# Token mix one slot early, six expert tiles ahead of the gates' transposes, and a new order of steps in a hybrid block

## The diff under test

- The step a_mix of attention A (VectorE forms the four mixed inputs) leaves the list of its layer and becomes the last list of the slot before.
- The expert layer runs six first-layer tiles, not four, ahead of the transposes of the gates, and each later pair of tiles follows the expert that is three ahead of its own; the softmax stands after two tiles. The bank uses of the gates' transposes and of the bias move accordingly.
- The steps of attention A, of the setup and all merged orders are new.
- In the norm of queries and keys the factor 1/C moves out of the power: one GpSimd operation (ms) goes, and a VectorE operation multiplies as well as adds.

```diff
--- before.py
+++ after.py
@@ -69,14 +69,14 @@
 
 
 STEPS_M, STEPS_N = ["m_stats", "m_xhat", "m_xT"], ["n_stats", "n_xhat", "n_xT"]
-STEPS_A = ["a_mix", "a_proj", "a_norm", "a_scale", "a_qkT", "a_kst", "a_q0", "a_klev0", "a_q1", "a_klev1", "a_qp2", "a_ks",
-           "a_prod0", "a_lev0", "a_u", "a_z0", "a_zero", "a_klev2", "a_prod1", "a_cp0", "a_cp1", "a_state", "a_prod2", "a_qp3",
-           "a_klev3", "a_prod3", "a_lev2", "a_r0", "a_z1", "a_klev4", "a_cp2", "a_lag0", "a_qp4", "a_cp3", "a_r1", "a_lag1",
-           "a_ylag1", "a_lev4", "a_cp4", "a_r2", "a_lag2", "a_ylag2", "a_qst", "a_den", "a_rden", "a_y", "a_ylag3", "a_gr",
+STEPS_A = ["a_mix", "a_proj", "a_norm", "a_scale", "a_qkT", "a_kst", "a_klev0", "a_q0", "a_q1", "a_ks", "a_prod0", "a_prod1",
+           "a_prod2", "a_u", "a_klev1", "a_state", "a_lev0", "a_zero", "a_r0", "a_klev2", "a_klev3", "a_cp0", "a_lag0", "a_qp2",
+           "a_klev4", "a_qp3", "a_qst", "a_z0", "a_cp1", "a_r1", "a_z1", "a_prod3", "a_lag1", "a_qp4", "a_lev2", "a_cp2",
+           "a_r2", "a_cp3", "a_ylag1", "a_lev4", "a_lag2", "a_ylag2", "a_cp4", "a_ylag3", "a_den", "a_rden", "a_y", "a_gr",
            "a_att", "a_out"]
-STEPS_F = ["f_stats", "f_xhat", "f_xT", "f_logits", "f_softmax", "f_tile0", "f_choose", "f_tile1", "f_tile2", "f_tile3", "f_gT"]
+STEPS_F = ["f_stats", "f_xhat", "f_xT", "f_logits", "f_tile0", "f_tile1", "f_softmax", "f_tile2", "f_tile3", "f_choose", "f_tile4", "f_tile5", "f_gT"]
 for _e in range(E):
-    STEPS_F += [f"f_moe{_e}"] + ([f"f_tile{2 * _e + 4}", f"f_tile{2 * _e + 5}"] if 2 * _e + 4 < NT else []) + (["f_bias"] if _e == 0 else [])
+    STEPS_F += [f"f_moe{_e}"] + (["f_bias"] if _e == 0 else []) + ([f"f_tile{2 * _e + HBUF}", f"f_tile{2 * _e + HBUF + 1}"] if 2 * _e + HBUF < NT else [])
 STEPS_B = ["b_qk0"] + [f"b_v{n}" for n in range(4)] + ["b_xp"] + [f"b_v{n}" for n in range(4, 2 * CH)]
 STEPS_B += ["b_xl", "b_s0", "b_vp0", "b_s1", "b_qk1", "b_vp1", "b_s2", "b_vp2", "b_vp3", "b_vpre"]
 for _g in range(NG - 1):
@@ -94,7 +94,7 @@
     a += [("a_y", 2), ("a_o", 3)]
     f = [("f_xT", 5), ("f_l", 6)]
     for i in range(NT):
-        f += [("f_gT", 5)] if i == 4 else [("f_b", 5)] if i == 6 else []
+        f += [("f_gT", 5), ("f_b", 5)] if i == HBUF else []
         f.append((f"f_z{i}", 5 + i % 2))
     f += [(f"f_o{i}", 7) for i in range(E)]
     m, n_ = [("m_xT", 5)], [("n_xT", 5)]
@@ -133,29 +133,30 @@
 
 BANK_USES, BANK_COUNT = bank_uses()
 
-STEPS_S = ["s_mask", "s_set", "s_pow", "s_run6", "s_w0", "s_run8", "s_lm", "s_run12", "s_w1", "s_run7", "s_lo0", "s_run13",
-           "s_lo2", "s_lo1", "s_end"]
+STEPS_S = ["s_set", "s_mask", "s_pow", "s_w0", "s_lm", "s_lo0", "s_run12", "s_w1", "s_run7", "s_lo1", "s_run8", "s_run6",
+           "s_run13", "s_lo2", "s_end"]
 STEPS_W = ["s_w2", "s_w3", "s_lo3", "s_lo4", "s_lo5"]
 
 
-PHASES = {"first": ((STEPS_M, 0), (STEPS_A, 0), (STEPS_S, 0), (STEPS_M, 1)), "a1_f0": ((STEPS_A, 1), (STEPS_F, 0), (STEPS_N, 0), (STEPS_W, 0)),
-          "b0_f1": ((STEPS_B, 0), (STEPS_F, 1), (STEPS_N, 1)), "b1_g0": ((STEPS_B, 1), (STEPS_F, 0), (STEPS_M, 0)),
-          "a0_g1": ((STEPS_A, 0), (STEPS_F, 1), (STEPS_M, 1)), "g1": ((STEPS_F, 1),)}
-PHASES.update({"a3_f2": ((STEPS_A, 1), (STEPS_F, 0), (STEPS_N, 0)), "b2_f3": PHASES["b0_f1"], "b3_g2": PHASES["b1_g0"][:2]})
+MIX, REST_A = STEPS_A[:1], STEPS_A[1:]
+PHASES = {"first": ((STEPS_M, 0), (STEPS_A, 0), (STEPS_S, 0), (STEPS_M, 1), (MIX, 1)), "a1_f0": ((REST_A, 1), (STEPS_F, 0), (STEPS_N, 0), (STEPS_W, 0)),
+          "b0_f1": ((STEPS_B, 0), (STEPS_F, 1), (STEPS_N, 1)), "b1_g0": ((STEPS_B, 1), (STEPS_F, 0), (STEPS_M, 0), (MIX, 0)),
+          "a0_g1": ((REST_A, 0), (STEPS_F, 1), (STEPS_M, 1), (MIX, 1)), "g1": ((STEPS_F, 1),)}
+PHASES.update({"a3_f2": ((REST_A, 1), (STEPS_F, 0), (STEPS_N, 0)), "b2_f3": PHASES["b0_f1"], "b3_g2": PHASES["b1_g0"][:2]})
 SLOTS = (("a1_f0", "b0_f1", "b1_g0", "a0_g1"), ("a3_f2", "b2_f3", "b3_g2", "g1"))
 TURNS = {
-    "first": "22022200321111131122211131111111111212111111121111111211111111112121111",
-    "a1_f0": "001111103111111011001001111001010000000010310011100110010301000000110003100000002003002020",
...
+    "first": "222000221113111211211111111111111111112111111111112131113142211111212221",
+    "a1_f0": "33110101111101110131111111011110000000101100001000110000000000010000001030100000202300020",
...
              "0002000",
...
 }
 
 
@@ -178,9 +179,11 @@
     "b_rTf": 4, "b_rqT": 4, "b_rTh": 4, "b_rTl": 4, "b_rr": 4, "b_ssv": 4, "b_xpre": 1, "b_xpreh": 1, "b_xprel": 1, "b_ysq": 8, "f_acc": 8, "f_ex": 1, "f_gate": 1, "f_gst": 2,
     "f_lg2": 1, "f_mv": 1, "f_rstd": 1, "f_xh": 1,
     "f_xhat": 1, "m_mv": 1, "m_rstd": 1, "m_xhat": 1, "n_mv": 1, "n_rstd": 1, "n_xh": 1, "n_xhat": 1, "n_xl": 1, "step_a_dve": 4, "a_z": 1,
-    "step_a_pool": 1, "step_b_dve": 2, "step_f_dve": 15, "step_f_pool": 1, "step_m_dve": 1, "step_m_pool": 1,
+    "step_b_dve": 2, "step_f_dve": 15, "step_f_pool": 1, "step_m_dve": 1, "step_m_pool": 1,
     "step_n_dve": 1, "step_n_pool": 1,
 }
+
+AHEAD = {"a_xm": 4, "step_a_dve": 1}
 
 
 def hybrid_block_kernel(nc: bass.Bass, a, out):
@@ -215,7 +218,7 @@
         half, sgn = sb("half", [P, 1]), sb("sgn", [P, 1])
         lmask = sb("lmask", [P, len(LEVELS) - PLAIN, CH * 64], U8)
         mhalf, phalf = sb("mhalf", [P, 16]), sb("phalf", [P, 8])
-        lneps, overc = sb("lneps", [P, CH]), sb("overc", [P, 8])
+        lneps = sb("lneps", [P, CH])
         rows2 = sb("rows2", [P, 4, 2])
         tick, unread = sb("tick", [P, 1]), sb("unread", [P, 16])
 
@@ -251,7 +254,7 @@
         xTs = sb("xTs", [P, T + 1])
         xdiff = cut(0)
         xm = {n: cut(1 + i) for i, n in enumerate("qkvg")}
-        ssq, ms, nrm, nrme, rn = (sb(n, [P, 8]) for n in ("ssq", "ms", "nrm", "nrme", "rn"))
+        ssq, nrm, nrme, rn = (sb(n, [P, 8]) for n in ("ssq", "nrm", "nrme", "rn"))
         qk_n = cut(6, 2).rearrange("p (a c n) -> p a c n", a=2, c=CH)
         qe, ke = cut(8), cut(9)
         vtok = cut(10).rearrange("p (c n) -> p c n", c=CH)
@@ -376,8 +379,8 @@
 
                 for name, n in list(self.given.items()):
                     if name[name.startswith("step_") * 5] == phase:
-                        assert PER.get(name, 1) == n, (name, n)
-                        del self.given[name]
+                        assert n - PER.get(name, 1) in ((0, AHEAD[name]) if name in AHEAD else (0,)), (name, n)
+                        self.given[name] = n - PER.get(name, 1)
                 m, r = self.runs[phase]
                 self.runs[phase] = (m, r + 1)
 
@@ -484,10 +487,10 @@
             pool.wait_ge(S("pool_setup"), 1)
             pool.affine_select(out=ident[:, :], in_=ident[:, :], compare_op=ALU.not_equal, fill=1.0, base=0,
                                pattern=[[-1, P]], channel_multiplier=1).then_inc(S("ident"), 1)
-            for t, v in ((mhalf, -0.5), (phalf, 0.5), (lneps, LN_EPS), (overc, 1.0 / C)):
+            for t, v in ((mhalf, -0.5), (phalf, 0.5), (lneps, LN_EPS)):
                 pool.memset(t[:, :], v).then_inc(S("filled_once"), 1)
             pool.memset(klev01[:, :, :], 0.0).then_inc(S("filled_once"), 1)
-            pool.wait_ge(S("filled_once"), 5)
+            pool.wait_ge(S("filled_once"), 4)
 
             def s_mask():
 
@@ -525,9 +528,7 @@
             def a_norm():
 
                 pool.wait_ge(S("a_ssq"), k.at("a_ssq", 8))
-                pool.tensor_tensor(ms[:, :], ssq[:, :], overc[:, :], ALU.mult).then_inc(k.gives("step_a_pool"), 1)
-                pool.wait_ge(S("step_a_pool"), k.now("step_a_pool"))
-                pool.tensor_tensor(nrm[:, :], ms[:, :], phalf[:, :], ALU.pow).then_inc(k.gives("a_nrm"), 1)
+                pool.tensor_tensor(nrm[:, :], ssq[:, :], phalf[:, :], ALU.pow).then_inc(k.gives("a_nrm"), 1)
 
             def a_klev(i):
 
@@ -1129,7 +1130,7 @@
 
             def a_scale():
                 dve.wait_ge(S("a_nrm"), k.at("a_nrm", 1))
-                ts(nrme[:, :], nrm[:, :], Q_EPS, None, ALU.add).then_inc(k.gives("step_a_dve"), 1)
+                ts(nrme[:, :], nrm[:, :], C ** -0.5, Q_EPS, ALU.mult, ALU.add).then_inc(k.gives("step_a_dve"), 1)
                 dve.wait_ge(S("step_a_dve"), k.now("step_a_dve"))
                 dve.reciprocal(rn[:, :], nrme[:, :]).then_inc(k.gives("step_a_dve"), 1)
                 dve.wait_ge(S("step_a_dve"), k.now("step_a_dve"))
```

More of the change, by code:

```diff
@@ L145 @@
+PHASES.update({"a3_f2": ((REST_A, 1), (STEPS_F, 0), (STEPS_N, 0)), "b2_f3": PHASES["b0_f1"], "b3_g2": PHASES["b1_g0"][:2]})
 SLOTS = (("a1_f0", "b0_f1", "b1_g0", "a0_g1"), ("a3_f2", "b2_f3", "b3_g2", "g1"))
 TURNS = {
-    "first": "22022200321111131122211131111111111212111111121111111211111111112121111",
-    "a1_f0": "001111103111111011001001111001010000000010310011100110010301000000110003100000002003002020",
-    "b0_f1": "1000010001000010111010101101010001010001010001100001010000110101011000000001010011000000100200000002"
+    "first": "222000221113111211211111111111111111112111111111112131113142211111212221",
```

(12 more changed lines are left out.)

## The computation

```python
# attention A
xx = jnp.pad(x, ((0, 0), (1, 0), (0, 0)))[:, :-1]
xq = x * mix_q + xx * (1.0 - mix_q)          # likewise xk, xv, xg
q, k, v = xq @ Wq.T, xk @ Wk.T, xv @ Wv.T
g = jax.nn.sigmoid(xg @ Wg.T)
norm = jnp.linalg.norm(x, axis=-1, keepdims=True) / jnp.sqrt(jnp.float32(x.shape[-1]))
rms = scale * (x / (norm + eps))             # x is q or k here
q_exp, k_exp = jnp.exp(rmsnorm(q, norm_scale)), jnp.exp(rmsnorm(k, norm_scale))
A = w[None, :, :, None] * A + kt[..., None] * vt[..., None, :]    # per token
z = w[None] * z + kt
S = jnp.einsum('bhd,bhde->bhe', qt, A)
att = g * (S / Z_scalar); return att @ Wo.T
# expert layer: E = 8 experts, D = 128, H = 256, the best K = 2 by softmax
probs = jax.nn.softmax(x @ gate_w.T + gate_b)
topk_vals, topk_idx = jax.lax.top_k(probs, K)
h = jax.nn.relu(jnp.einsum('bsd,edh->bseh', x, w1) + b1)
expert_out = jnp.einsum('bseh,eho->bseo', h, w2) + b2
return jnp.sum(sel * topk_vals[..., None], axis=2)
# block
x = x + attn_a(layernorm(x)); x = x + ffn(layernorm(x))
x = x + attn_b(layernorm(x)); x = x + ffn(layernorm(x))
```

## Baseline

| | |
|---|---|
| median of 3 runs | 614.51 us (614.39 to 617.33) |
| the profiled execution | 618.54 us, span 616.3 us |
| mean granted TensorE clock | 0.966 |
| TensorE matmul (PE) busy | 548.9 us (89%), 4408 instructions |
| VectorE (DVE) busy | 386.4 us (63%) |
| ScalarE (ACT) busy | 280.0 us (45%) |
| GpSimd (POOL) busy | 209.5 us (34%) |

### Its profile

How to read it: one execution, slowest core, us unless ns; L and a number is a source line. 1 busy time by engine, 2 the same in 40 slices (tenths; PEclk the granted TensorE clock), 3 DMA queues, 4 the chain that set the end, 5 groups by cost and what they waited for, 6 DMA issues and landing times. The chain is left out here.

```text
span 616.3 us, 11553 instructions
## 1 busy us (share of the span) xinstructions
PE 548.9 (89%) x4408; PEld 418.9 (68%) x4408; DVE 386.4 (63%) x976; ACT 280.0 (45%) x641; POOL 209.5 (34%) x196
## 2 busy tenths in 40 slices
PE   4886898899999899998898699889999999999596
PEld 4765686666658666577687488656667877667385
DVE  7785669964567845466566684685555865556521
ACT  3502550377642666532441254147654266761141
POOL 4531187102235103342266145500424401335033
PEclk9986999999999999998899989999999999999699
DMA  8000000000000000001000000000000000000000
GB/s 287 27 2 1 1 2 1 1 1 2 1 2 1 1 1 2 1 2 35 1 1 19 19 1 2 1 1 1 2 1 2 1 1 2 2 1 18 0 1 17
DMA packets 6644, 7.10 MB, mean 12 GB/s; under 512 B 696, under 2 KB 5824, under 8 KB 6336
## 3 DMA queue, kind: packets, MB, share of 16 engines
q1 hardware_dynamic: 6592, 6.38, 3.2%
HBM read 5.33 MB, written 1.05 MB: 10 GB/s over the span
## 5 line engine op out<-in xcount | busy, mean ns | idle before, releaser
L910 PE MATMUL banks<-w,big 128*128 128x128 f32 x1024 | 127.0, 277 | 2.1 <-DVE big L1311 1.4
L910 PEld LDWEIGHTS banks<-w,big 128*128 128x128 f32 x1024 | 121.4, 192 | 10.1 <-issue 6.5
L696 ACT ACTIVATE big<-banks,cols 128x512 f32<-128x512 f32 x128 | 87.4, 703 | 61.1 <-PE banks L779 60.6
L584 POOL TENSOR_TENSOR x<-x,big 128x512 f32<-128x512 f32 x32 | 41.8, 1308 | 188.3 <-DVE x L1302 134.1
L584 POOL TENSOR_TENSOR x<-x,part 128x512 f32<-128x512 f32 x28 | 37.3, 1334 | 76.9 <-DVE part L1311 76.9
L777 PE MATMUL banks<-fxh,w1h 128*128 128x512 f32 x128 | 59.9, 468 | 2.8 <-ACT big L696 2.0
L967 PE MATMUL banks<-big 128*64 128x512 f32 (+3 forms) x384 | 57.0, 439 | 0.4 <-DVE vpre L1344 0.2
L1364 DVE TENSOR_TENSOR big<-banks,vpre 128x512 f32<-128x512 f32 x32 | 22.1, 692 | 52.4 <-PE banks L967 52.4
L589 POOL TENSOR_TENSOR rr<-ssv,mhalf 128x16 f32<-128x16 f32 x16 | 46.6, 2914 | 24.1 <-DVE ssv L1372 23.6
L729 ACT ACTIVATE big<-banks 128x512 f32<-128x512 f32 (+1 forms) x96 | 45.3, 550 | 19.6 <-PE banks L952 19.4
L778 PE MATMUL banks<-fxl,w1h 128*128 128x512 f32 x128 | 51.9, 405 | 0.0
(11 more groups left out here) (229 smaller groups left out, 1061.1 us busy)
## 6 DMA issues: line engine op xcount, KB each, us to landing
x<-in_x SPq DMA_DIRECT2D x4, 256.0 KB, 3.0
big<-in_w1L SPq DMA_DIRECT2D x1, 1024.0 KB, 6.4
w<-in_w2L SPq DMA_DIRECT2D x1, 1024.0 KB, 10.2
result<-xout SPq DMA_DIRECT2D x4, 256.0 KB, 2.3
big<-in_WbvT SPq DMA_DIRECT2D x1, 512.0 KB
wbo<-in_WboT SPq DMA_DIRECT2D x1, 512.0 KB
xn<-in_x SPq DMA_DIRECT2D x2, 256.0 KB, 10.1
wa_all<-in_WaT SPq DMA_DIRECT2D x1, 320.0 KB, 4.3
```

Of the source, the lines that this page charges most:

```text
L584: pool.tensor_tensor(y[:, :, :], x[:, :, :], part[n % 2], ALU.add).then_inc(k.gives("f_acc"), 1)
L696: act.activation(hbuf[:, i % HBUF, :], bank_of(use)[:, :], ACT.Relu, bias=b1c[:, i:i + 1]).then_inc(drained(use), 1)
L910: ins = mm(bank_of(use)[:, cs(c)], hbuf[:, i % HBUF, cs(c)], w2[:, i, :], start=(i == 2 * n), stop=(i > 2 * n))
```

## A guess before measuring

TensorE, busy 89% of the span, was taken as the bound, with short waits at seams. Gains of 6.6 + 2 + 0.8 + 0 + 1 = 10.4 us, less 1.4 returning, left 9 us: 605.5 us, range 597 to 613.

## Measured

The edit cost 0.92% of the run time.

| | before | after |
|---|---|---|
| median | 615.92 us (614.39 to 617.48, 4 runs) | 623.61 us (621.92 to 624.31, 4 runs) |
| ratio to before | | 1.0092, 95% interval 1.006 to 1.0123 |
| profiled execution, span | 618.54 us, 616.3 us | 621.92 us, 620.1 us |
| PE busy, mean granted clock | 548.9 us, 0.966 | 542.5 us, 0.981 |

The account below looks back on a forecast made before the run.

Parts of the forecast that it names:

- The wait for the mix, 6.6 us, goes: Before attention's projections at 52, 287 and 347 us: TensorE's waits for VectorE's token mix vanish, 6.6 us in all.
- The clock comes back at the seams, 2 us of a possible 4.2 us: Projections at 52 and 287 us, following at once, regain some of 2.6 + 1.6 = 4.2 us; 2 counted.
- The GpSimd operation that goes is worth 0.8 us: Wait for scaled queries and keys, 6.2 us in three places, shrinks by 0.28 us in each, about 0.8.
- Part of the mix wait returns, 1.4 us: Part of the mix wait turns into a wait for the next input in the chain, 1.4 us taken off.
- The expert change is about zero: Last slot: two more tiles cover the 0.91 us gates wait, an added back-to-back expert joint costs 0.88 us; about zero.
- In the mixed slots few waits are due to expert tiles: Remark beside the expert term, on slots mixing attention and experts; no size of its own was given.
- The new order gains 1 us: New merged order across the kernel: 1 us of gain, as the remaining waits are scattered.
- The strongest way to the other side: Early mix and new order delay VectorE's attention chain, 1 to 2 us per slot over eight; 622 us; slower 0.08.

## Looking back

### Why the prediction was wrong

The prediction said 605.5 us, 1.5% faster; the kernel takes 623.61 us, 0.9% slower.

**The main cause.** In the four slots that interleave attention B with an expert layer, and in the last slot, the new list of the expert layer together with its new merged order leaves TensorE idle for longer. The list computes six first-layer tiles of the experts ahead of the gates' transposes instead of four, and leaves none between the last three experts. With the expert list and the merged order of before put back only in these five slots, everything else as changed, the kernel took 613.75 us, 0.66% faster than before (interval 0.36 to 0.95%), instead of 0.92% slower. The four slots with attention B took 340.3 us before, 349.9 us with the change, and 343.2 us with the old list and order back in them. TensorE's idle time in them was 12.1, 18.7 and 11.6 us, at nearly the same busy time in the last two. So 6.7 us of the loss belong to the list and its order in the four slots and 2.1 us to the last slot, 44.75 us against 46.86 us. Of the other 2.9 us in the four slots 1.8 us come with the early mix: with it alone the slot that ends at 287 us was longer by that much, as some of the next projections fall inside it.

How far the list and how far the order is to blame is shown from one side only. A kernel that kept the order strings, the softmax and the choice of before in these slots and only moved the tiles and the bias took 357.0 us in the four, 13.9 us more than with the old list. The new order, with the softmax behind two tiles, got back 7.2 us of that. The old strings were made for the old list and place two of the last experts side by side, so the 13.9 us contain that joint. The old list under the new order was not run.

**How it costs.** The second layer of every expert fills the same PSUM bank, so TensorE may begin the next expert only when VectorE has scaled the last one out of it. One pair of tiles (1.5 us of TensorE) between two experts covers that: in the last slot no wait is seen where a pair stands. With the tiles three experts ahead, the last three experts have none left between them. The last slot has nothing else to interleave and shows it bare: two waits of 0.88 us between experts where the kernel before had one, and a new one of 0.98 us, because the bias now takes the bank of tile 6 just ahead of it and the tile waits for VectorE to add it. The two new waits are 1.9 us, in a slot that is 2.07 us longer. The two more tiles ahead of the gates' transposes did not cover the wait for the gates, 0.94 us where it was 0.91 us: the exponential of the softmax now stands behind two of ScalarE's tile evictions. Before, it began as soon as VectorE had its input ready; after, 1.65 us later than that. With the softmax ahead of all tiles and six tiles ahead of the gates, the wait for the gates in this slot was gone (0.18 us, for ScalarE, was left there). The exponential before:

```profile
582.30 0.23 ACT L683 ACTIVATE ex<-lg 128x32 f32<-128x32 f32 x1 [4.46 <-DVE lg L1258]
```

and after:

```profile
583.81 0.19 DVE L1259 TENSOR_TENSOR lg<-lg,m 128x32 f32<-128x32 f32 x1
...
585.07 0.69 ACT L697 ACTIVATE big<-banks,cols 128x512 f32<-128x512 f32 x1 [1.06 <-PE banks L780]
585.65 0.22 ACT L684 ACTIVATE ex<-lg 128x32 f32<-128x32 f32 x1
```

The joints between experts are a matter of one PSUM bank. The Trainium skill, PSUM — Partial Sum Buffer, section "PSUM bank collisions raise a hardware error", asks that engines be kept apart by bank with semaphores; the kernel does so, and the waits of 0.88 and 0.98 us show what this costs here when two uses of one bank stand next to each other.

In the slots with attention B the new order spreads the last experts apart, so that there TensorE waits for experts little (0.2 us). It waits at attention's own chains. With the change the matmuls that spread the norm over the heads wait for ScalarE 3.7 us in four places; that wait is not among PE's waits in the kernel before, nor with the old list and order back. In one of these slots the kernel after shows

```profile
452.12 0.91 PE L987 MATMUL banks<-rTs,hsel 128*128 128x256 f32 x4 [1.12 <-ACT big L733]
...
466.73 0.92 PE L987 MATMUL banks<-rTs,hsel 128*128 128x256 f32 x4 [0.72 <-ACT big L733]
```

where the kernel before put an expert ahead of the same matmuls (`L986` there) and a pair of tiles between their halves, and had waits of 0.2 us:

```profile
450.13 1.95 PE L910 MATMUL banks<-w,big 128*128 128x128 f32 x16
451.84 0.48 PE L986 MATMUL banks<-rTs,hsel 128*128 128x256 f32 x2
...
453.23 0.50 PE L777 MATMUL banks<-fxh,w1h 128*128 128x512 f32 x1 [0.21 <-ACT big L696]
...
454.05 0.40 PE L986 MATMUL banks<-rTs,hsel 128*128 128x256 f32 x2
...
454.65 2.02 PE L910 MATMUL banks<-w,big 128*128 128x128 f32 x16 [0.20 <-DVE part L1311]
```

That tiles taken early are missing later explains only a part. In this slot the last tile starts 55.1 us after the start of the slot, where it started 67.9 us after it in the kernel before, and the second wait above has no tile left to cover it. Behind the first wait, however, an expert follows at once, which another order could have put ahead of it; and in the last of the four slots the last tile stands later than before (70.8 us against 62.3 us) and TensorE idles 4.8 us against 1.8 us. These waits are due to list and order together, and no run separates the two under the new order.

**Point by point.**

- *The wait for the mix, 6.6 us, goes.* Right: 0.2 us is left, and VectorE had room for it. The three slots with attention A became 9.7 us shorter; 7.8 us of that come with the early mix alone, which made one slot with attention B 1.8 us longer in turn.
- *The clock comes back at the seams, 2 us of a possible 4.2 us.* The size was too small and the reason only half right. The 24 projection matmuls took 2.84 us instead of 5.49 us at 52 us and 2.94 us instead of 4.57 us at 287 us, two of the seams where one slot joins the next: the whole 4.2 us. The early mix alone gave the whole 1.6 us at 287 us, but at 52 us it brought them only to 4.30 us, 1.2 us of 2.6. The rest came with the new order of the first slot, which puts 38 filler matmuls (of the identity matrix, their results unused) right ahead of the seam: between 46 and 51 us the granted clock was 1.00, against 0.50 with the early mix alone. With the change but the old order of the first slot, where the fillers stand earlier, the projections took 4.25 us, the slot behind had a clock of 0.90 instead of 0.97, and the whole kernel took 628.79 us, 1.45% slower than before. The Trainium skill, TensorE: Matmul & The Clock Gate, section "What's actually happening", has two states of TensorE's clock, set by how busy the engine was lately; the granted clock of the rows agrees, 0.50 (1.2 GHz) behind the idle seam before and 1.00 with the fillers.
- *The GpSimd operation that goes is worth 0.8 us.* Not isolated; the wait it belongs to went from 6.2 us in three places to 5.0 us in four.
- *Part of the mix wait returns, 1.4 us.* The mechanism was there, and larger. With the early mix alone the kernel gained 0.63% (3.9 us), where the terms for the mix, its return and the clock add up to 7.2 us. TensorE's waits for the next normalised rows grew from 15.6 us to 18.0 us, and there was a price elsewhere: VectorE's 4.6 us of mixing stood ahead of the denominator's transpose and the first slot ended 2.55 us later.
- *The expert change is about zero.* This is the step that failed. It was read from the last slot alone, and even there one wait was missed (the bias in the tiles' bank) and one counted as covered that stayed (the gates). "In the mixed slots few waits are due to expert tiles" was taken as if a slot without such waits could not get any. The four slots with attention B were 96% busy with the old list and order. The list alone cost 13.9 us there under the old order; list and order together, as the change has them, cost 6.7 us there and 2.1 us in the last slot, where the sum had nothing.
- *The new order gains 1 us.* Not shown by itself, and with this list mis-sized. With the early mix, the new list and the old orders the kernel took 663.69 us, so for this list the new orders are worth 6%; they repair most of what the list breaks. Against the early mix alone under the old order, the new list and the new orders together lose about 1.6% (1.0092 over 0.9937).
- *The strongest way to the other side* named attention's chain held back in every slot, and 622 us. The time is near it, but by another way: the slots with attention A gained 9.7 us, and the first, the last and those with attention B lost 13.5 us.

Left open is whether some other order would let the new list reach the old one, and what the new order would do with the old list; neither was run. Nor were the parts of the new order in the slots with attention A taken apart. Kept with the old list and order in the other slots they brought the kernel to 0.9934 of the time before, the same as the early mix alone (0.9937).

### What to carry to other kernels

A stretch with few waits is not a stretch that an earlier start of its filler leaves alone. Independent matmuls are what cover the other layer's chains, and the list and the order in which they are merged were fitted to each other: the new list cost 13.9 us in four slots under the strings made for the old one. Before moving independent work, look at where it stands now, at which chain each piece covers, and at which bank or buffer its neighbours share; a slot that runs bare at its end (here the last one) shows part of the price before anything is built. Read a change that touches many slots slot by slot between fixed marks: here gains of 9.7 us and losses of 13.5 us hid behind a difference of 3.8 us in the span.

### What the runs showed of the hardware

- Fillers seem to pay by where they stand (their place was not changed alone). With 38 filler matmuls right ahead of the seam the granted clock between 46 and 51 us was 1.00, and the slot behind it took 59.93 us; with the old first slot it was 0.50, and the slot behind took 64.46 us. With the early mix alone it was 0.50 too, and the slot behind took 60.68 us, so not all of the 4.5 us is the fillers' doing.
- The new order has no fillers at the start; the kernel before had 12 ahead of the first transposes and 16 right ahead of the first projections. The 24 first projections took 4.85 us instead of 2.84 us, the first 11 of them 2.37 us. The profile gives 1.00 as the granted clock there in both kernels, so it does not show that the clock was the cause.
- A better clock did not mean a faster kernel: a mean of 0.981 at 623.61 us against 0.966 at 615.92 us.
